# Attention slots with TensorE's side work placed anew, two spare banks in turn, and some of VectorE's work on GpSimd

### What is the reference?

```python
x = x + attention(layernorm(x), ctx, wq, bq, wk, bk, wv, bv, wo, bo)   # layer 0: plain softmax
x = x + top1_mixture_of_8_experts(layernorm(x))
x = x + alibi_attention(layernorm(x), ctx, W_q, W_k, W_v, W_o, pos, mask)   # layer 1
x = x + spiking_ffn(layernorm(x))
# layer 0, 8 sequences of 256 tokens, 128 features, 16 heads of 8, float32:
scores = einsum('bthd,bshd->bhts', wq, wk) / sqrt(8); probs = softmax(scores)
attn = einsum('bhts,bshd->bthd', probs, wv) @ wo.T + bo
# layer 1:
scores = scores - slope[h] * (query_pos - key_pos)      # mask: -inf where 0 (here all 1)
m = max(scores, axis=-1); e = exp(scores - m)
attn = e / (1.0 + sum(e))
```

### What was edited?

- TensorE's work between the pairs is put in another order: pv of group 3 and the turn of the maxima after pair 0, first output transpose and transpose of x after 1, and so on, with at most about two items after each pair. M[0] now serves the transposed maxima, xn, q, k, v and group 1; M[1] the output transposes, the output projection and groups 0, 2, 3.
- Layer 0: the maximum is one float16 number (`shift`, one operation on VectorE) instead of three parts; the softmax does not depend on the shift. Layer 1: all three parts stay, in five operations on GpSimd.
- The scaling of the layer norm goes from VectorE to GpSimd; its moments are taken later in the slot.
- The value bias is multiplied by wo once and added to ob; ob is added to X by GpSimd. The one in layer 1's denominator comes as a bias of ScalarE's copy, and the residual is added in one operation.
- The keys' high halves are sent before the low ones are there; in layer 0 the experts' weights are loaded earlier in the slot. ScalarE's copies follow TensorE's order.

```diff
     slopes = (2.0 ** (-8.0 / H)) ** np.arange(1, H + 1, dtype=np.float64)
...
                 if s == -1 and ly["bias"]:
                     pe.wait_ge(loaded_x, 16 * N_LOADS_X)
+                    pe.matmul(M[1][:, 0:D], vb[:, :], W["o", 0][:, :], start=True, stop=True).then_inc(ly["vb_turned"], 1)
...
+                def next_m_turn():
+                    if new:
+                        pe.wait_ge(ly["k_copied"], b + 3)
+                    else:
+                        pe.wait_ge(ly["mT_copied"], 2 * b + 2)
+                    m_turn(b + 1, par1, 0)
+                gate = s == B and ly["bias"]
                 pair(0)
                 if ffn and s == B:
                     pe.wait_ge(ly["exp_done"], 8 * B - 1)
                     ffn_start(ffn, -2)
+                if old:
+                    pe.wait_ge(ly["o_copied"], 4 * b - 1)
+                    pv(b - 1, par1, 3)
                 if cur:
+                    if not old:
+                        pe.wait_ge(ly["v_copied"], b + 1)
+                    m_turn(b, par, 1)
+                pair(1)
+                if old:
+                    pe.wait_ge(ly["o_copied"], 4 * b)
+                    o_turn(0)
                 if new:
                     pe.wait_ge(ly["xn_ready"], b + 3)
+                    if cur:
+                        pe.wait_ge(ly["mT_copied"], 2 * b + 2)
...
                     for q in range(QT):
                         mm = pe.transpose(M[0][:, q * P:(q + 1) * P], xn[par][:, q, :], eye[:, :])
                     mm.then_inc(ly["xnT_done"], 1)
+                if gate:
+                    gate_products(pe, 0, 2)
+                pair(2)
                 if new:
                     pe.wait_ge(ly["xnT_copied"], b + 3)
                     pe.matmul(M[0][:, 0:S], W["q", ly["index"]][:, :], xnT[:, :], start=True,
                               stop=True).then_inc(ly["q_done"], 1)
+                if old:
+                    pe.wait_ge(ly["ot_norm"], 2 * b - 1)
+                    o_turn(1)
+                if gate:
+                    gate_products(pe, 2, 4)
+                pair(3)
...
                 if old:
                     pe.wait_ge(ly["ot_norm"], 2 * b)
...
+                pair(4)
+                if ffn and s == B - 1:
+                    ffn_start(ffn, -3)
+                if nxt and ly["bias"]:
+                    next_m_turn()
                 if cur:
                     if old:
                         pe.wait_ge(ly["aT_copied"], b)
+                    elif ly["bias"]:
+                        pe.wait_ge(ly["ob_made"], 1)
+                    pv(b, par, 0)
+                if nxt and ly["position"]:
+                    next_m_turn()
+                pair(5)
+                if nxt:
+                    pe.wait_ge(ly["mT_copied"], 2 * b + 3)
+                    for k in range(QT):
+                        mm = pe.matmul(M[0][:, k * D:(k + 1) * D], ctxT[par1][:, k * P:(k + 1) * P],
+                                       W["v", ly["index"]][:, :], start=True, stop=True)
+                    mm.then_inc(ly["v_done"], 1)
+                if old:
+                    if cur:
+                        pe.wait_ge(ly["o_copied"], 4 * b + 1)
+                    pe.wait_ge(ly["aT_copied"], b)
+                    for q in range(QT):
+                        mm = pe.matmul(M[1][:, q * D:(q + 1) * D], aT[:, q * P:(q + 1) * P], W["o", ly["index"]][:, :],
+                                       start=True, stop=True)
+                    mm.then_inc(ly["op_done"], 1)
+                pair(6)
+                if cur:
+                    if nxt:
+                        pe.wait_ge(ly["v_copied"], b + 2)
+                    else:
+                        pe.wait_ge(ly["mT_copied"], 2 * b + 2)
+                    pv(b, par, 1)
+                pair(7)
+                if cur:
+                    if old:
+                        pe.wait_ge(ly["x_added"], b)
                     else:
                         pe.wait_ge(ly["o_copied"], 4 * b + 1)
                     pv(b, par, 2)
...
+                act.activation(Osb[par][:, g, :], M[O_BANK[g]][:, 0:S], ACT.Identity,
+                               bias=rows[:, 2:3] if ly["position"] else 0.0).then_inc(ly["o_copied"], 1)
...
+                if new and not keys_ahead(ly, s):
+                    keys_on_scalar(act, ly, b, nxt)
+                if nxt and ly["bias"]:
+                    m_copy(b + 1, 0)
+                exp(4)
+                if ffn and s == B - 1:
+                    ffn_start(ffn, -3)
+                if nxt and ly["position"]:
+                    m_copy(b + 1, 0)
+                if cur:
+                    if older:
+                        act.wait_ge(ly["ot_done"], 2 * b - 2)
+                    o_copy(b, par, 0)
+                exp(5)
+                exp(6)
+                if cur:
+                    o_copy(b, par, 1)
                 exp(7)
                 if cur:
                     o_copy(b, par, 2)
...
+        def norm_apply_on_gpsimd(pool, ly, b, nxt, par):
+            pool.wait_ge(ly["xrstd"], b + 1)
+            if nxt:
+                pool.wait_ge(ly["xnT_done"], b - 1)
+            for q in range(QT):
+                i = pool.tensor_scalar(xn[par][:, q, :], X[:, b * QT + q, :], mv[:, q, 0:1], rstd[:, q:q + 1],
+                                       ALU.subtract, ALU.mult)
...
+                if h == 0 and b >= 2:
+                    v.wait_ge(ly["m_parts"], 2 * b - 2)
                 v.tensor_reduce(nm[par][:, h // 8, :, h % HG, h // HG % 2], S1[h % 2][:, :, :], AX.X, ALU.max, negate=True)\
...
+            def shift(b, par, half):
                 v.wait_ge(ly["max_done"], 16 * b + 8 * half + 8)
+                if b >= 2:
                     v.wait_ge(ly["mT_done"], 2 * b - 3 + half)
+                v.tensor_scalar(mparts[par][:, half, :, :, 0, :].rearrange("p q i g -> p (q i) g"),
+                                nm[par][:, half, :, :, :].rearrange("p q i g -> p (q i) g"), 1.0 / MROW, None, ALU.mult) \
+                 .then_inc(ly["m_parts"], 1)
...
-                if ly["position"]:
-                    v.tensor_scalar(rsum[:, q, :], ot[:, :, DH], 1.0, None, ALU.add).then_inc(ly["ot_sum"], 1)
-                    v.wait_ge(ly["ot_sum"], 2 * b + q + 1)
-                    v.reciprocal(rc[:, q, :], rsum[:, q, :]).then_inc(ly["o_rc"], 1)
-                else:
-                    v.reciprocal(rc[:, q, :], ot[:, :, DH]).then_inc(ly["o_rc"], 1)
+                v.reciprocal(rc[:, q, :], ot[:, :, DH]).then_inc(ly["o_rc"], 1)
...
+                if cur and ly["bias"]:
+                    shift(b, par, 1)
                 r(0)
...
+                if ahead and cur:
+                    norm_sums(v, b + 3, ly["norm_own"])
+                elif ahead and not gathering:
+                    norm_stats(v, b + 3, ly["norm_own"], ly["xvar"], applied(b + 3))
...
+                if s == -1 and ly["bias"]:
+                    v.wait_ge(ly["vb_turned"], 1)
+                    v.tensor_tensor(ob[:, :], ob[:, :], M[1][:, 0:D], ALU.add).then_inc(ly["ob_made"], 1)
                 r(1)
...
+                if old:
+                    o_norm(b - 1, 0)
                 r(2)
...
+                if old:
+                    o_norm(b - 1, 1)
                 r(3)
...
+                if nxt and ly["bias"]:
+                    shift(b + 1, 1 - par, 0)
                 r(4)
+                if ahead and cur:
+                    norm_moments(v, b + 3, ly["norm_own"], ly["xvar"], applied(b + 3))
...
                 r(5)
+                if nxt:
+                    v.wait_ge(ly["v_done"], b + 2)
+                    if old:
+                        v.wait_ge(ly["pv_done"], 4 * b)
+                    v.tensor_copy(Vt[1 - par][:, :, :, 0:DH], M[0][:, 0:S].rearrange("p (k h d) -> p k h d", k=QT, h=H)) \
+                     .then_inc(ly["v_copied"], 1)
...
                 if old:
                     v.wait_ge(ly["op_done"], b)
                     if ly["bias"]:
                         v.wait_ge(ly["x_biased"], b)
-                    for q in range(QT):
-                        x = X[:, (b - 1) * QT + q, :]
-                        i = v.tensor_tensor(x, M[0][:, q * D:(q + 1) * D], x, ALU.add)
-                    i.then_inc(ly["x_added"], 1)
+                    x = X[:, (b - 1) * QT:b * QT, :].rearrange("p q d -> p (q d)")
+                    v.tensor_tensor(x, M[1][:, 0:S], x, ALU.add).then_inc(ly["x_added"], 1)
+                r(7)
...
+            def parts(b, par, half):
+                own = nm[par][:, half, :, :, :].rearrange("p q i g -> p (q i) g")
+                part = [mparts[par][:, half, :, :, c, :].rearrange("p q i g -> p (q i) g") for c in range(PARTS)]
+                rest = mr[:, :, :].rearrange("p q (i g) -> p (q i) g", i=HG)
+                base = 8 * b + 4 * half
+                pool.wait_ge(ly["max_done"], 16 * b + 8 * half + 8)
+                if b >= 2:
```

(156 more changed lines are left out.)

101 lines of the change are left out of this document (16 added, 85 removed).

### What did one profiled run look like?

How to read it: one execution, slowest core, us unless ns; L and a number is a source line. 1 busy time by engine, 2 the same in 40 slices (tenths; PEclk the granted TensorE clock), 3 DMA queues, 4 the chain that set the end, 5 groups by cost and what they waited for, 6 DMA issues and landing times.

```text
span 463.4 us, 9602 instructions
## 1 busy us (share of the span) xinstructions
PE 342.8 (74%) x3228; PEld 198.5 (43%) x3228; DVE 344.0 (74%) x1058; ACT 268.9 (58%) x473; POOL 89.2 (19%) x117
## 2 busy tenths in 40 slices
PE   1688888888877842899942758888898877787662
PEld 0233333343433531899941213334343333476561
DVE  5798999999987548365714698999999984359764
ACT  2227877777777500464511227876777677537785
POOL 3211110322101001754127611110111000011100
PEclk9999999999999955799985557999999999979997
DMA  5133233313311220455212212111211100000001
GB/s 150 55 105 97 65 109 90 103 28 86 84 54 50 69 80 6 98 149 140 51 48 64 79 30 61 50 35 44 64 39 35 44 8 4 0 1 1 25 23 45
DMA packets 36065, 27.43 MB, mean 59 GB/s; under 512 B 5952, under 2 KB 32064, under 8 KB 36016
## 3 DMA queue, kind: packets, MB, share of 16 engines
q1 hardware_dynamic: 32896, 23.51, 17.4%
q0 software_dynamic: 1248, 2.56, 2.5%
q10 hardware_dynamic: 1872, 0.72, 0.7%
HBM read 14.25 MB, written 4.13 MB: 40 GB/s over the span
## 4 chain that ended last, share of the span: by engine, by line
PE 42%; DVE 25%; issue 10%; ACT 10%; DMA 8%; POOL 3%; SPq 1%; another core or an unknown queue 0%; ACTq 0%; DVEq 0%; POOLq 0%
DVE nm L635 14%; PE M L337 11%; PE S L286 8%; PE M L421 4%; PE S L1348 3%; ACT Pt L514 2%; PE M L394 2%; PE S L1202 2%; ACT spike L1410 2%; DMA Pt<-in_mask 2%; PE M L464 2%; PE S L1183 2%; DMA sorted_y<-ysb 2%; PE M L415 1%; DMA Qt<-q_const 1%
## 5 line engine op out<-in xcount | busy, mean ns | idle before, releaser
L635 DVE TENSOR_REDUCE nm<-S 128x2 f32<-128x512 f32 x256 | 163.2, 684 | 18.4 <-PE S L286 15.5
L514 ACT ACTIVATE Pt<-S 128x1024 f32<-128x1024 f32 x128 | 130.3, 1021 | 61.1 <-PE S L295 59.7
L286 PE MATMUL S<-Kt,Qt 32*128 32x256 f16 x512 | 85.5, 298 | 38.7 <-DVE nm L635 29.0
L295 PE MATMUL S<-Qt,Kt 32*128 32x256 f16 x512 | 75.2, 282 | 0.0
L337 PE MATMUL M<-Pt,Vt 128*32 128x256 f32 x1024 | 70.3, 393 | 2.0 <-issue 1.1
L286 PEld LDWEIGHTS S<-Kt,Qt 32*128 32x128 f16 x512 | 23.8, 94 | 97.4 <-DVE nm L635 71.1
L613 POOL TENSOR_TENSOR rstd<-ve,mhalf 128x2 f32<-128x2 f32 x26 | 18.9, 728 | 213.0 <-DVE ve L601 213.0
L337 PEld LDWEIGHTS M<-Pt,Vt 128*32 128x32 f32 x1024 | 27.2, 110 | 26.5 <-issue 10.1
L1228 ACT ACTIVATE hf<-S,b1c 128x128 f32<-128x128 f32 x92 | 26.0, 369 | 18.1 <-PE S L1183 15.5
L502 ACT ACTIVATE Osb<-M 128x256 f32<-128x256 f32 x64 | 24.5, 383 | 15.2 <-PE M L337 15.1
L1100 POOL DMA_INDIRECT xt<-normed_x,source x23 | 22.5, 980 | 34.1 <-DVE source L1018 17.0
(11 more groups left out here) (166 smaller groups left out, 540.0 us busy)
## 6 DMA issues: line engine op xcount, KB each, us to landing
w_ff<-in_w SPq DMA_DIRECT2D x8, 512.0 KB, 3.9
ctxT<-in_ctxT SPq DMA_DIRECT2D x16, 128.0 KB, 2.6
Pt<-in_mask SPq DMA_DIRECT2D x8, 256.0 KB
Qt<-q_hi SPq DMA_DIRECT2D x28, 64.0 KB, 1.9
Kt<-k_hi SPq DMA_DIRECT2D x28, 64.0 KB, 1.9
sorted_y<-ysb SPq DMA_DIRECT2D x23, 64.0 KB
Kt<-k_lo SPq DMA_DIRECT2D x16, 64.0 KB, 1.9
Qt<-q_const SPq DMA_DIRECT2D x16, 64.0 KB, 2.1
```

The lines of the kernel that those rows point to most:

```text
L286: mm = pe.matmul(S1[h % 2][:, q, :], Qt[b % NBUF][rows_of(h), h // HG, q * P:(q + 1) * P], Kt[b % NBUF][rows_of(h), h // HG, :], start=Tru ...
L295: mm = pe.matmul(S2[pair % 2][:, hh, k, :], Kt[b % NBUF][rows_of(h), h // HG, k * P:(k + 1) * P], Qt[b % NBUF][rows_of(h), h // HG, :], st ...
L514: act.activation(Pt[i // 2][:, 2 * j:2 * j + 2, :].rearrange("p a n -> p (a n)"), S2[i % 2][:, :, :, :].rearrange("p a k n -> p (a k n)"), ...
L635: v.tensor_reduce(nm[par][:, h // 8, :, h % HG, h // HG % 2], S1[h % 2][:, :, :], AX.X, ALU.max, negate=True)\
```

### How fast was the old version?

| | |
|---|---|
| time, median of 3 | 466.46 us (464.54 to 467.11) |
| profiled execution | 465.25 us, span 463.4 us |
| TensorE busy | 342.8 us (74%) |
| VectorE busy | 344.0 us (74%) |
| ScalarE busy | 268.9 us (58%) |
| GpSimd (POOL) busy | 89.2 us (19%) |
| L635 maxima, 256 | 163.2 us busy, 684 ns each |
| L514 exponentials, 128 | 130.3 us busy, 1021 ns each |
| stretches | attention 0 to about 155 us, experts to about 260, attention to about 395, spiking layer to the end |

### Did it help?

Run time went down by 4.2%.

The changed kernel took 448.24 us (median of 10 runs, 444.65 to 448.99) against 467.11 us (10 runs): a ratio of 0.958, 95% interval 0.955 to 0.962. The gain is about 19 us, where 12 were forecast. The profiled execution has a span of 446.3 us against 463.4.

The account below looks back on a forecast made before the run. No engine alone bounded the slots; a chain alternating between VectorE and TensorE did, TensorE becoming the limit afterwards. Fourteen slots gaining 0.8 to 0.9 us give 12 us, layer ends about 1 us either way: 455 us, range 448 to 463.

Parts of the forecast that it names:

- uneven placing: Attention slots: TensorE's other work, about 0.6 us between some pairs, none between others, costs what neither engine's sum asks for.
- VectorE's relief: Work taken off VectorE per slot: about 2.3 us in layer 1, 2.2 in layer 0, leaving some 12.4 of 14.6.
- TensorE's work as fixed at 14.0 us a slot: Attention slots: TensorE's work stays at 17.55 us in 20, or 14.0 us a slot, and becomes the limit.
- handshakes and waits: Attention slots: handshakes and a few in-order waits on top of TensorE's 14.0 us, giving 15.1 us a slot.
- 0.8 to 0.9 each and 12 us in all: Gain in the fourteen attention slots that have both halves: 0.8 to 0.9 us a slot, 12 us together.
- The ends give or take about 1 us: Ends of the two attention layers, outside the fourteen slots: they change the time by about 1 us either way.
- POOL has room: Attention slots: POOL can take the moved work; operations of 128x8 took 0.2 us there.
- The feared outcome: POOL's chain delays the maxima's transposition, VectorE waits for POOL: 1.2 us a slot, ending at 470 us; slower: chance 0.07.
- The chain of five: Layer 1's maxima parts on POOL: 1.3 us against 0.8 on VectorE, hidden behind a pair's scores and 1.0 us of products.

### Why was the prediction right in its direction and wrong in its size?

**What was claimed and held.** The forecast was 455 us from 466, because VectorE and TensorE limited each other and uneven placing cost what neither sum asked for. The kernel came to 448.24 us, faster, at the lowest edge of the range of 448 to 463; its gain of 18.9 us, against the 467.11 us measured beside it, is a little more than that edge allowed (18.5 from 466.46). That the placing counts is right, and a run shows it: with one 1.0 us group of products and its copy moved behind the next pair, everything else as in the changed kernel, a slot grew from 13.39 to 14.25 us. What the slot would then be limited by was wrong.

**The main cause.** It is TensorE's new order together with VectorE's relief, and neither alone. Slots of layer 0 and 1 took 16.05 and 15.91 us before; 15.90 and 15.80 with only VectorE's relief, about four fifths of it in layer 0 and a third in layer 1 (462.1 us in all); 15.00 and 14.60 with VectorE's work put back and the new order kept (457.9 us); 13.39 and 13.49 with both (448.2 us). Under the old order the relief could bring little, since slots had a floor of 15.1 to 15.3 us there: that is what they took when the maxima were cut to a quarter of their columns and VectorE was busy only 9.17 us of 15.08. Under the new order VectorE's old work was the wall, busy 14.19 of 14.60 us. The new order went with ScalarE's new order and the earlier sending of keys and weights in every run, so their share in it is not shown.

**The step that failed.** The prediction took TensorE's work as fixed at 14.0 us a slot, from 17.55 us busy in 20, made that the new limit, and added 1.1 us of handshakes and waits to reach 15.1 us a slot. Slots came to 13.4 us, below the alleged floor: TensorE's busy time was 12.8 to 12.9 us, and only 0.5 to 0.8 us came on top. Nor was TensorE the only limit left: VectorE was busy 12.99 of 13.39 us in layer 0 and 12.75 of 13.54 in layer 1, and with the maxima cut to a quarter of their columns slots fell further, to 12.1 to 12.9 us. Busy time is not work here. The record of a score matmul is 273 ns long up to its modelled end, and up to eight such records lie side by side. With the new order and VectorE's old work, the 64 score matmuls of a slot cover 5.7 us; in the changed kernel 4.7 us, and 3.2 us when the maxima are light. The whole of TensorE's slot in layer 1 went from 13.67 to 12.78 us in the changed kernel and to 11.42 us with light maxima, for the same matmuls. The Trainium skill gives one reason on its page "TensorE: Matmul & The Clock Gate", section "Step-by-step: what each phase is for": the drain of one matmul overlaps the fill of the next, so an isolated one costs much more than one in a stream. The traces agree that records overlap, and by more than one pair at a time: 64 records of 273 ns, 17.5 us if laid end to end, stand in 3.2 us.

**Terms of the sum.** Slots gained 2.66 us in layer 0 and 2.42 in layer 1 in steady state, and 29 us over all fourteen, where 0.8 to 0.9 each and 12 us in all were reckoned. VectorE's relief was sized somewhat high: 2.2 to 2.3 us a slot forecast, 1.7 measured in layer 0 and 1.9 in layer 1, where its busy time went from 14.65 to 12.75 us against 12.4 forecast. "The ends give or take about 1 us" was wrong the other way: 12.0 us were given back outside these slots: 1.6 ahead of layer 0, 8.6 between the layers' slots and 1.8 after them. The two misses partly cancel, and that the time came as near as 7 us is luck: with the slots' 29 us right and the ends at 1 us, the forecast would have been about 437 us, 11 us off.

**Where it was given back.** The largest part is POOL at the start of the layers. The prediction moved the normalisation to POOL because "POOL has room". That was true of steady slots (busy 5.75 of 13.54 us) and false at the start of layer 1, where POOL issues gathers one after another and its 799 ns per normalisation, twice a sequence, stands between them. With the normalisation of the first slots back on VectorE, and nothing else changed, the kernel took 443.7 us, and the stretch between the slots of the two layers, grown by 8.6 us in the change, shrank by 5.5. For the price of the operation itself, the Trainium skill, page "GPSIMD Engine Reference", section "4.1 Engine selection", advises VectorE for elementwise work, and 799 ns against VectorE's 354 for 128x128 agrees. The section also calls GpSimd roughly line-rate for operations with one input; for this one, which has one tile as input, the measurement differs by a factor of 2.3, and the measurement decides.

**The feared outcome.** The strongest way to a slower kernel was POOL's longer chain for the maxima and VectorE waiting for POOL, at 1.2 us a slot. It did not come. The chain of five took 1.3 us (316.9 to 318.2 us in the trace, operations of 200 to 223 ns), as estimated, and TensorE's weight loads waited for its last step 0.4 us a slot in layer 1. VectorE's wait is there too: in layer 1 one small operation a slot took 571 ns instead of 168 (shown in the last section). Both together are 0.8 us a slot, which is an upper bound for what they cost, and the slot took 13.5 us even so.

**What stays open.** How much of the order's worth is the even placing and how much the turns of the two banks was not separated; that a misplaced item costs 0.86 us shows the first counts. Which engine holds the 13.4 us slot now, with VectorE and TensorE both at 94 to 97%, was not separated either. What cost the remaining 3.1 us between the layers is open: TensorE's granted clock was at half for 51.2 us around there, against 44.4 us before. What made the clock fall in the tails was not tried.

### What carries over to other kernels?

When two engines feed each other pair by pair, lay out the side work of the first so that each gap is as long as the second's step, and relieve the second in the same change: measured singly, the order brought about 9.6 us and the relief (a part of it) 5.3, together 19. Do not take an engine's busy time as its floor when its instructions are short and pipelined; cut the other engine's work in an experiment and read the slot. Before moving work to an engine with room on average, look at the stretch where that engine is in the path.

### What did the runs show of the hardware?

VectorE can stand still behind POOL. Timeline of the changed kernel, VectorE's operation and POOL's beside it:

```profile
318.31 0.57 DVE L610 TENSOR_SCALAR ve<-mv 128x2 f32<-128x2 f32 x1
```

```profile
318.18 0.67 POOL L763 TENSOR_TENSOR k_lo<-kf,k_hi 128x256 f16<-128x256 f32 x1
```

The operation with two elements a partition starts after POOL's and ends at 318.88 us, right after POOL's at 318.85; before the change it took 168 ns. In layer 0 of the changed kernel it starts at 69.20 us, after POOL's has ended (68.99), and takes 0.17 us. The maxima beside POOL's work, which read PSUM, stayed at 685 ns. The Trainium skill, page "SBUF — State Buffer", section "SBUF: two separate sides", calls the port pair that the two engines share, for the VectorE operations that need it, an exclusive lock: the one that starts first gets it for the whole instruction, and the other is blocked. This pair of rows agrees.

TensorE's granted clock fell earlier in the denser kernel. Before, it stayed at its full level (2.4 GHz) in both attention layers almost to their ends (403 us in layer 1). After, it was at half (1.2 GHz) for 3.4 us at 120.8 and at 134.4 us in layer 0, for 6.8 us from 356.3 us and again from 373.4 us, in the last two slots of layer 1, where sixteen products of a group took 1.94 us instead of 1.07:

```profile
357.84 1.94 PE L338 MATMUL M<-Pt,Vt 128*32 128x256 f32 x16
363.17 1.07 PE L338 MATMUL M<-Pt,Vt 128*32 128x256 f32 x16
```

Over the 40 us up to 340 us, at full clock, TensorE had been busy 95%; before the change it was busy 87% over 320 to 360 us. With the start of the layers repaired the half-clock stretches in the tail were longer, 20.5 us against 17, and the end took 2.1 us more.
